# Who multiplies the fresh keys by their reciprocal norm in a projection stage: VectorE in one product, or ScalarE in four

### What does this kernel compute?

```python
def _rmsnorm(t, w):
    var = jnp.mean(t * t, axis=-1, keepdims=True)
    return t * jax.lax.rsqrt(var + EPS) * w
...
q = jnp.einsum('bsd,ed->bse', x, Wq).reshape(bsz, seqlen, HQ, D)
k = jnp.einsum('bsd,ed->bse', x, Wk).reshape(bsz, seqlen, HK, D)
v = jnp.einsum('bsd,ed->bse', x, Wv).reshape(bsz, seqlen, HK, D)
q = _rmsnorm(q, q_norm_w)
k = _rmsnorm(k, k_norm_w)
pos = cache_seqlens[:, None] + jnp.arange(seqlen)[None, :]
q = _rope(q, pos)
k = _rope(k, pos)
# attention of q over the paged cache's 512 keys and the 32 fresh ones,
# the output projection with Wo, the residual, then
# x + einsum('bct,bcd->bdt', x, weights[condition])
```

### What does the change do?

VectorE's product of a key unit with its reciprocal norm is taken out. ScalarE does it as four scaled copies of 128 columns, one per head, with `k_rs` of that head as the scale per partition. It does them for the unit before the one whose bank it has just copied (for the last key unit, at once), and ahead of its copy of the transposed unit. VectorE's sum stays in `m1` (two buffers), which VectorE and ScalarE both hold until the copies are done.

```diff
@@ TensorE @@
-                    wait(pe, rp_done, turned(v) + 1)
+                    if kind(v) == "k":
+                        wait(pe, scaled, turned(v) + 1)
+                    else:
+                        if not u.static() and u.j < 2:
+                            pe.wait_ge(scaled, KU)
+                        wait(pe, add_done, turned(v) + 1)
@@ ScalarE, after the copy to raw @@
+                ready = [u.back(1)] if not u.static() or u.n() != 2 * KU - 1 else [u.back(1), u]
+                for y in ready:
+                    if not y.within(NU) or kind(y) != "k":
+                        continue
+                    n, p2 = turned(y), y.slot(2)
+                    wait(act, add_done, n + 1)
+                    wait(act, rs_done, n + 1)
+                    wait(act, t_done, n - 3)
+                    for h in range(4):
+                        cols = slice(h * D, (h + 1) * D)
+                        sc = nc.scalar.mul(rp[:, y.slot(4), cols], m1[:, p2, cols], k_rs[:, p2, h:h + 1])
+                    sc.then_inc(scaled, 1)
@@ GpSimd @@
-                wait(pool, rp_done, n - 1)
+                wait(pool, add_done, n - 1)
@@ VectorE @@
-                wait(dve, rp_done, n - 1)
+                wait(dve, add_done, n - 1)
+                if u.static():
+                    wait(dve, scaled, min(n - 1, KU))
                 nc.vector.tensor_tensor(heads4(m1[:, p2, :]), heads4(raw[:, p2, :]),
                                         rope_c[:, qk, tile:tile + 1, :].to_broadcast([P, 4, D]), ALU.mult).then_inc(m1_done, 1)
                 wait(dve, m2_done, n + 1)
                 wait(dve, m1_done, n + 1)
-                wait(dve, t_done, n - 3)
                 if qk:
                     nc.vector.tensor_tensor(m1[:, p2, :], m1[:, p2, :], m2[:, p2, :], ALU.add).then_inc(add_done, 1)
-                    wait(dve, add_done, n + 1)
-                    wait(dve, rs_done, n + 1)
-                    nc.vector.tensor_tensor(heads4(rp[:, u.slot(4), :]), heads4(m1[:, p2, :]),
-                                            k_rs[:, p2, :].unsqueeze(2).to_broadcast([P, 4, D]), ALU.mult).then_inc(rp_done, 1)
                 else:
-                    nc.vector.tensor_tensor(rp[:, u.slot(4), :], m1[:, p2, :], m2[:, p2, :], ALU.add).then_inc(rp_done, 1)
+                    wait(dve, t_done, n - 3)
+                    nc.vector.tensor_tensor(rp[:, u.slot(4), :], m1[:, p2, :], m2[:, p2, :], ALU.add).then_inc(add_done, 1)
```

More of the change, by code:

```diff
@@ L278, in project @@
         ss_done, ms_done, rs_done = sem("ss_done"), sem("ms_done"), sem("rs_done")
-        m2_done, add_done, rp_done = sem("m2_done"), sem("add_done"), sem("rp_done")
+        m2_done, add_done, scaled = sem("m2_done"), sem("add_done"), sem("scaled")
         t_done, t_evac = sem("t_done"), sem("t_evac")
```

### What does the profiler show before the change?

One profiled execution on the slowest core, in us unless ns is written; L12 is line 12 of the kernel. 1 busy time (PEld: TensorE's weight loads), 2 busy tenths in 40 slices (PEclk: granted clock), 3 DMA queues, 4 the chain that ended last, 5 costly groups with the idle time before them and its releaser, 6 DMA issues. The chain is left out here.

```text
span 1154.0 us, 26597 instructions
## 1 busy us (share of the span) xinstructions
PE 1106.5 (96%) x7128; PEld 976.0 (85%) x7128; DVE 900.0 (78%) x1734; ACT 642.9 (56%) x1433; POOL 673.4 (58%) x727
## 2 busy tenths in 40 slices
PE   7988999999959999999999999999999997999998
PEld 5866788888849999999999999999999996888885
DVE  6299988888878878787887788778877876777776
ACT  4344455555537777777777777777777771000000
POOL 0178898889957676767676767676767640000000
PEclk9999999999969999999999999999999998999999
DMA  6566333343266988888979798989798854687641
GB/s 239 202 181 170 109 120 119 119 140 100 83 182 231 306 271 304 272 310 269 304 257 323 261 309 262 315 263 310 265 309 265 302 186 166 216 265 250 208 155 73
DMA packets 204525, 259.35 MB, mean 225 GB/s; under 512 B 20036, under 2 KB 168004, under 8 KB 202053
## 3 DMA queue, kind: packets, MB, share of 16 engines
q1 hardware_dynamic: 184514, 191.61, 51.0%
q0 software_dynamic: 18432, 67.12, 17.0%
q10 hardware_dynamic: 1538, 0.13, 0.1%
HBM read 218.82 MB, written 39.98 MB: 224 GB/s over the span
## 5 line engine op out<-in xcount | busy, mean ns | idle before, releaser
L895 POOL TENSOR_SCALAR k_hi<-k_raw 128x544 fp32r<-128x544 f32 x256 | 186.4, 728 | 146.4 <-PE scores L780 142.2
L823 PE MATMUL outT<-pT,v_raw 128*128 128x128 f32 x2048 | 270.4, 275 | 0.0
L823 PEld LDWEIGHTS outT<-pT,v_raw 128*128 128x128 f32 x2048 | 248.8, 192 | 0.0
L966 DVE CUSTOM_DVE_ANT_0 prob<-scores,mask 128x544 f32<-128x544 f32 x256 | 184.4, 720 | 66.1 <-PE scores L780 52.1
L854 ACT ACTIVATE prob<-prob,nbias,q_scale 128x544 f32<-128x544 f32 x256 | 215.6, 842 | 13.5 <-DVE nbias L972 10.2
L978 DVE TENSOR_TENSOR k_lo<-k_raw,k_hi 128x544 fp32r<-128x544 f32 x256 | 202.0, 789 | 24.9 <-POOL k_hi L895 23.9
L181 POOL DMA_INDIRECT v_raw<-in_v_c,row_now x128 | 191.8, 1499 | 36.7 <-issue 23.7
L842 ACT COPY pT<-probsT 128x512 f32<-128x512 f32 x256 | 149.9, 586 | 110.7 <-PE probsT L798 105.3
L778 PE MATMUL scores<-k_hi,q_hi 128*128 128x272 f32 x512 | 190.3, 372 | 16.6 <-DVE k_lo L978 16.5
L491 POOL TENSOR_TENSOR o_raw<-o_raw,v_raw 128x256 f32<-128x256 f32 x160 | 142.4, 910 | 28.3 <-ACT o_raw L450 27.7
L798 PE MATMUL probsT<-ident,prob 128*128 128x128 f32 x1024 | 153.8, 273 | 0.4 <-ACT pT L842 0.4
(11 more groups left out here) (113 smaller groups left out, 1895.4 us busy)
## 6 DMA issues: line engine op xcount, KB each, us to landing
k_raw<-in_kT SPq DMA_DIRECT2D x512, 128.0 KB
kq_fresh<-o_raw SPq DMA_DIRECT2D x80, 256.0 KB, 2.3
q_raw<-kq_fresh SPq DMA_DIRECT2D x32, 512.0 KB, 6.6
k_raw<-r_sums SPq DMA_DIRECT2D x7, 2048.0 KB, 11.2
heads_out<-o_out SPq DMA_DIRECT2D x32, 384.0 KB, 2.9
o_raw<-heads_out SPq DMA_DIRECT2D x6, 2048.0 KB, 9.5
wo_raw<-in_w_all SPq DMA_DIRECT2D x11, 1024.0 KB, 5.9
k_raw<-kq_fresh SPq DMA_DIRECT2D x64, 128.0 KB
```

The source lines that it names most:

```text
L823: mm = nc.tensor.matmul(out, v_raw[:, par, c, hd], pT[:, w.slot(2), c * P:(c + 1) * P], start=(c == 0 and w.slot(GROUP) == 0), stop=False, ...
L895: nc.gpsimd.tensor_scalar(split_out(k_hi, u), head_keys(par, h), 1.0, 1.0, ALU.mult, ALU.mult).then_inc(khi_done, 1)
L966: nc.vector.tensor_tensor_reduce(halves(prob[:, p4, :]), scores(v), halves(mask[:, places(h).start * S:places(h).start * S + KEYS]), 1.0, ...
```

### What were the times without the change?

| | |
|---|---|
| time, median of 3 runs | 1155.88 us (1154.87 to 1156.74) |
| the profiled execution: its own time, its span | 1156.33 us, 1154.0 us |
| busy share of the span: PE, DVE, ACT, POOL | 96%, 78%, 56%, 58% |
| granted TensorE clock, mean of the span | 0.985 |
| product of the keys with `k_rs` (L590), x16 | first starts at 61.1 us, last at 123.2 us |
| addition of the keys (L587), x16 | 0.691 to 0.693 us |
| last addition of the queries (L593) starts at | 326.6 us |
| ScalarE's copy of a bank to `raw` (L450) | 0.582 us |
| ScalarE's copy of a transposed unit (L463) | 0.604 us |
| idle time of PE before the transposes (L419), until L590 was done, 61 to 123 us | 7.9 us in 7 waits |

### Did it help?

The kernel now needs 0.93% less time.

The changed kernel takes 1144.39 us (median of 5 runs, 1143.86 to 1146.05) against 1155.44 us before in the same runs (1154.56 to 1156.74): a ratio of 0.9907, 95% interval 0.9896 to 0.9917. That is 11.05 us less. The range held the time; the forecast saving was 8.4 us.

The account below looks back on a forecast made before the run. VectorE bounded the keys at 4.14 us per unit; at 3.5 after the change, 15 units save 9.6 us, less a good 1 us for filling and draining, 8.4 us: likeliest 1147.5 us, between 1143.5 and 1152.

Parts of the forecast that it names:

- what bounds the key units: First stage, keys: VectorE, busy 57.19 of 62.10 us against TensorE's 52.41, sets the 4.14 us per key unit.
- the saving is passed on: Queries and attention behind the keys: TensorE stays busy there, so what the keys save moves everything forward one for one.
- the loop of power, scaled copies, bank copy and sine products: Changed key units, ScalarE and GpSimd: 6.7 us, with handovers about 6.9, for two units; 3.5 us per unit taken.
- the scaled copies: ScalarE, key units: four copies add 1.0 us per unit, from a 128-column copy's 0.254 us; ScalarE then about 3.1 us.
- the way to a slower kernel: ScalarE, key units: copies at 0.6 us each, 4.5 us per unit, kernel at 1162 us; chance of slower 0.05.
- filling and draining: Ends of the key stretch: a good 1 us taken off the 9.6 us saving, leaving 8.4 us.
- The 4.14 us per unit: Key units before the change: 62.10 us for 15 periods, taken as VectorE's pace.
- the wait for the power: VectorE, key units before the change: 0.2 us idle per unit, which the change takes away.

### Why was the prediction right in its direction and short in its size?

**The main cause.** The kernel got 11.05 us faster because VectorE set the pace of the key units, at 3.86 us each, and without the product it no longer does: TensorE goes at 3.16 us each, near its own floor. That is 10.5 us over the key units. With a product of the same size put back on VectorE beside ScalarE's copies, its output unused, the time was 1155.84 us: 7.9 us were lost in the key units and 4.2 at the hand-over to the queries. With the product left out altogether it was 1139.71 us, with TensorE never idle in the keys, at 3.13 us each.

**Right: what bounds the key units, and that the saving is passed on.** The prediction read from busy times (VectorE 57.19 of 62.10 us, TensorE 52.41) that VectorE sets the pace, and said that what the keys save moves everything behind them one for one. The queries took 188.7 us before and after between the same units (the starts of ScalarE's squares of the 21st and the 80th unit), and from the first key unit to the last query unit it was 11.6 us less, against 11.05 in the time.

**Wrong in size: the loop of power, scaled copies, bank copy and sine products.** The prediction put it at 6.9 us for two units, so 3.5 us per unit, and thereby 9.6 us of gain. That is the term that was mis-sized, and the loop did not set the pace at all. One turn takes 6.4 us, and that is TensorE's time for two units. ScalarE waited for the power before only one of the 64 scaled copies, as the view of their line (L466) shows:

```profile
  DVE o_raw L605: 2.6, 3
  POOL k_rs L516: 0.4, 1
```

One turn of it in the changed kernel's timeline of ScalarE and GpSimd:

```profile
91.74 1.38 POOL L516 TENSOR_TENSOR k_rs<-ms,minus_half 128x4 f32<-128x4 f32 x1
...
93.21 1.28 ACT L466 ACTIVATE o_raw<-o_raw,k_rs 128x128 f32<-128x128 f32 x4
94.40 0.57 ACT L480 COPY o_raw<-TP 128x512 f32<-128x512 f32 x1
94.86 0.62 ACT L489 CAST w_hi<-wo_raw 128x512 fp32r<-128x512 f32 x1
...
95.44 0.60 ACT L452 ACTIVATE o_raw<-QP 128x512 f32<-128x512 f32 x1
95.94 0.58 ACT L455 COPY o_raw<-QP 128x512 f32<-128x512 f32 x1
96.60 1.43 POOL L508 TENSOR_TENSOR o_raw<-o_raw,v_raw 128x256 f32<-128x256 f32 x2 [0.27 <-ACT o_raw L455]
98.14 1.38 POOL L516 TENSOR_TENSOR k_rs<-ms,minus_half 128x4 f32<-128x4 f32 x1
```

From the start of one power to that of the next but one it is 98.14 - 91.74 = 6.40 us, with a whole weight cast in it, just two units of TensorE at 3.2. The steps of the loop need no more than that; how short it would be with TensorE out of the way, no run shows. Two things made the forecast too long. It priced the sine products at 1.9 us for two, as they were beside VectorE's product; here the next step starts 1.54 us behind them, and they average 868 ns each where they were 954. And it added the rows' durations and 0.2 us of handovers, while an instruction on ScalarE starts about 0.1 us before the row of the one ahead of it ends (the square lasts 0.60 us, the copy starts 0.50 behind it). At 3.16 instead of 3.5 us per unit the keys gave 5.1 us more than forecast.

**Right in outcome, a little low in price: the scaled copies.** The prediction took 1.0 us for four from the nearest row, a copy of 128 columns at 0.254 us, and named 0.6 us each as the way to a slower kernel. Four take 1.28 us, or (1.28 - 0.39) / 3 = 0.30 us from start to start. The row it was taken from reads PSUM, these copies read SBUF. The Trainium skill, in "VectorE: DVE Perf Modes", section "The TRN2 errata — SBUF-src ops pay a fixed extra latency per instruction", gives ScalarE 224 cycles plus one per element from SBUF and 172 from PSUM at 1.2 GHz, which for 128 columns makes 293 and 250 ns, an estimate from that page. The trace agrees with the first in the spacing of the starts, 0.30 us, while the row of one such copy lasts longer, 0.39 us; with the second it agrees in the mean of the rows, 0.254 us.

**Too small: the hand-over to the queries.** The prediction took off a good 1 us for filling and draining. TensorE idled 2.53 us there, because in the shared loop the transposes of the last key unit but one wait for the copies of the last. With that one wait lowered by one unit the kernel took 1141.72 us, 2.7 less, which is 13.9 us below the kernel before. That error had the opposite sign and hid part of the first: 5.1 us too little for the keys and 2.7 too little taken off for the hand-over leave 2.4 of the 2.65 us by which the forecast was short. That it came so near is in part luck.

**Not seen: the clock.** The 4.14 us per unit from which the prediction subtracted were read over 62.10 us that take in 3.2 us at half the clock, from 118.2 to 121.4 us. It took them for VectorE's pace. The slowed matmuls cost about 1.6 us, by the starts of TensorE's matmuls there, and the changed kernel, with its clock at 1.00 through the hand-over, no longer paid them. No run changes the clock alone, so this share of the 11.05 us is an estimate.

**Not seen: how the wait for the power lined the two engines up.** The prediction counted 0.2 us of idle time per unit for it, 3 us in all. With the kernel before multiplying by a constant and not waiting, 6.1 us were saved, 5.0 of them in the key units. The wait let VectorE start its product 0.11 to 0.13 us behind GpSimd's first sine product, and it then took about 1.15 us; a hair ahead of it, it takes 0.69, and GpSimd's two sine products take 1.96 or 2.40 us instead of 1.87. The Trainium skill, in "SBUF — State Buffer", section "Who interferes with whom", says that a VectorE instruction with two inputs in SBUF contends with a GpSimd instruction that reads SBUF, and that of two contenders for the shared ports the one that comes first holds them. The traces agree: 0.69 us when VectorE starts first and 1.15 when GpSimd does.

### What carries over to other kernels?

When an engine sets the pace of a stretch, what one instruction is worth on it is not its row alone: taking a two-input VectorE product away also shortened the low part of the weights (1212 to 684 ns) and GpSimd's sine products (954 to 868 ns), and lengthened a small VectorE instruction (0.17 to 0.53 us). Here these nearly cancelled: VectorE's busy time per key unit fell by 1.0 us, from 3.8 to 2.8, where the product's row was 1.15. Price a loop across engines by the spacing of starts in the timeline, not by a sum of durations. And where a loop over units of two kinds gets a wait on a counter, set it to the value that the unit in hand needs: one unit too many cost 2.7 us here.

### What did the runs show of the hardware that was not expected?

- Which of two engines starts first went with who was slowed, down to 0.01 us: the same product took 0.69 us when it started that much ahead of GpSimd's sine products, and 1.13 to 1.17 us when it started 0.11 to 0.13 us behind.
- VectorE's scaling of 4 columns (the mean square) took 0.17 us before the change, in the 15 key units from 61.1 to 123.2 us, and 0.53 us in the mean after it (0.17 to 0.75), with no change to it. It now mostly falls beside GpSimd's sine products, where before it stood in a time when GpSimd was idle. That part of VectorE's saved time was given back, unseen in any wait; what it is due to was not tried by itself.
- The length of TensorE's last gap did not tell whether its clock would fall. After 2.53 us idle in the changed kernel the granted clock stayed at 1.00. In the kernel before it fell to 0.50 from 118.2 to 121.4 us with no gap longer than 1.24 us ahead of it, in a stretch where TensorE had been busy for 4.83 of 7 us (111 to 118); it stayed there while TensorE was busy throughout. With a product put back on VectorE beside ScalarE's copies it fell during an idle time of 4.19 us, and TensorE then worked 5.3 us at 0.50. Part of what a stall costs comes in this way after the stall.
